# Attention times v moved to the transposes' PSUM banks from tile 8 on, zeros multiplied in front, constants in one load, and new orders on all engines

## The diff under test

1. From tile 8 on (`T_AV`), `av` writes into the two `P_T` banks, read as f32, and `aE` reads them there; `f0.4` and `f1.4` write into `P_C`. The waits on banks follow from one table for all banks (`before`, `free`).
2. `wu.n` on TensorE multiplies zeros n times (128x128x512, into `P_C`): 17 times ahead of the first transpose, and 4, 2 and 1 times among the first products. VectorE sets the zeros.
3. The identity matrix and gamma/beta come in one load at the front of SyncE's queue; epsilon and zero are set by GpSimd instead of loaded. Three loads on ScalarE's queue go.
4. All order strings are new; the pieces of one product may come in any order.

```diff
+T_AV = 8
+IN_C = {('f0', 4): 0, ('f1', 4): 1}
 PE_ORDER = """
-xnT.0 f0_0.0 xnT.1 f0_1.0 xnT.2 f0_0.1 xnT.3 f0_1.1 f0_0.2 f0_1.2 f0_2.2 f0_2.1 f0_3.2 f0_0.3 f0_1.3 f0_2.0 f0_3.0
+wu.17 xnT.0 xnT.1 f0_0.0 f0_1.0 f0_0.1 wu.4 f0_3.1 f0_1.1 f0_2.0 xnT.2 wu.2 wu.1 f0_2.1 xnT.3 f0_3.2 f0_3.0 f0_1.2
...
 ACT_ORDER = """
-sg.0 lnx.0 rsx.0 xnTe.0 lnx.1 lnx.2 rsx.1 rsx.2 sg.4 lnx.3 rsx.3 sg.1 lnx.4 rsx.4 xnTe.1 sg.5 xnTe.2 sg.2 xnTe.3 sg.3
+lnx.0 rsx.0 lnx.1 sg.0 rsx.1 sg.3 lnx.2 xnTe.0 sg.1 xnTe.1 rsx.2 sg.2 lnx.3 rsx.3 xnTe.2 lnx.4 rsx.4 xnTe.3 si0.0
...
 DVE_ORDER = """
-bn.0 agg.0 bn.1 xn.0 bn.2 agg.1 agg.2 bn.3 xn.2 agg.3 bn.4 xn.1 agg.4 wr.0 xn.3 xn.4 wr.1 wr.4 wr.3 wr.6 wr.2 wr.13
+bn.0 agg.0 bn.1 xn.0 agg.1 bn.2 agg.2 xn.1 bn.3 xn.2 agg.3 bn.4 xn.3 agg.4 wr.1 wr.6 wr.0 xn.4 wr.3 wr.4 wr.13 wr.2
...
 POOL_ORDER = """
-gs.0 wm.0 ws.0 wm.1 ws.1 wm.4 ws.4 wm.3 ws.3 wm.6 ws.6 wm.2 ws.2 wm.13 ws.13 wm.5 ws.5 wm.7 ws.7 dv0.15 wm.11 ws.11
+wm.1 ws.1 wm.0 ws.0 wm.6 gs.0 ws.6 wm.3 ws.3 wm.4 ws.4 wm.13 wm.2 ws.2 wm.7 ws.13 wm.11 wm.8 ws.7 wm.5 ws.5 dv0.15
...
 SP_ORDER = """
-x.0 stf.0 x.1 x.2 stf.4 x.3 x.4 stf.1 stq.0 stf.5 stf.2 stf.3 stq.1 stq.4 stf.6 stq.3 stf.7 stq.6 stq.2 stq.13 stq.7
+cg.0 x.0 stf.0 x.1 x.2 stf.3 stf.1 x.3 stf.2 x.4 stf.5 stq.1 stq.0 stq.6 stf.4 stf.6 stf.7 stq.3 stq.4 stq.13 stq.2
...
+        elif name == 'sc' or (name == 'av' and t < T_AV):
+            banks = ['c0', 'c1']
+        elif name == 'av':
+            banks = ['t0', 't1']
...
+        if k not in before:
+            before[k] = sorted({taken[b] for b in banks if b in taken})
+            taken.update({b: k for b in banks})
...
+        def av_half(t, r):
+
+            return P_C[:, r * 512:(r + 1) * 512] if t < T_AV else P_T[r][:, :].bitcast(F32)
...
+                if name == 'cg':
+                    sync.dma_start(out=eyegb[:, :], in_=eyegb_d).then_inc(eyegb_loaded, 16)
...
+            gpsimd.memset(cst[:, 0:1], EPS).then_inc(cst_set, 1)
+            gpsimd.memset(cst[:, 1:2], 0.0).then_inc(cst_set, 1)
...
+            vector.memset(g_sb[NG - 1][:, :], 0.0).then_inc(zero_set, 1)
...
-            scalar.dma_start(out=cst[:, :], in_=cst_d).then_inc(cst_loaded, 16)
-            scalar.dma_start(out=eye[:, :], in_=eye_d).then_inc(eye_loaded, 16)
-            scalar.dma_start(out=gb4[:, :], in_=gb4_d).then_inc(gb_loaded, 16)
...
+            def e_wu(n):
+                wait_zero(tensor)
+                for _ in range(n):
+                    ins = tensor.matmul(out=P_C[:, 0:512], lhsT=g_sb[NG - 1][:, 0:128], rhs=g_sb[NG - 1][:, 0:512],
+                                        start=True, stop=True)
+                return ins
...
-                free_c(('av', t))
+                free(('av', t))
...
-                            o = r * 512 + c * 64
-                            ins = tensor.matmul(out=P_C[w * 64:(w + 1) * 64, o:o + 64],
+                            ins = tensor.matmul(out=av_half(t, r)[w * 64:(w + 1) * 64, c * 64:c * 64 + 64],
```

More of the change, by code:

```diff
@@ new lines @@
+f0_2.2 f0_2.3 f0_1.3 f0_3.3 f0_0.2 f0_0.3 f1_1.1 xnT.4 f1_0.3 f1_2.3 f1_0.1 f1_1.3 f1_0.0 f1_1.2 f1_2.2 f1_3.0 f1_1.0
+f1_3.3 f1_0.2 f1.4 f1_2.1 f1_2.0 f1_3.2 f1_3.1 f0.4 q0.3 q0.0 q0.2 q0.1 q1.3 q1.0 q1.1 q1.2 qT.3 q1.4 q0.4 qT.0 k1.0
+qT.1 qT.2 k1.2 v0.1 k0.0 k0.2 k1.1 v0.4 kT.0 k0.4 kT.2 sc.0 v1.0 k1.3 qT.4 sc.2 k0.1 k1.4 v1.1 kT.1 k0.3 v0.0 sc.1
+xnT.5 kT.4 v1.2 v0.2 av.0 kT.3 q0.5 sc.3 k1.5 q1.5 av.1 p1.0 p0.0 f1.5 av.2 f0.5 sc.4 p1.1 v0.5 k0.5 p0.1 v1.4 v0.3
+p0.2 p1.2 sc.5 v1.5 v1.3 av.4 f0.6 v1.6 av.3 q1.6 q0.6 k0.6 k1.6 v0.6 p1.3 p0.4 k1.7 f1.6 p1.4 sc.6 p0.3 q1.7 k0.7
@@ new lines @@
+q0.7 v0.7 av.6 v1.7 f1.7 av.5 f0.7 p0.6 p1.6 q0.8 p0.5 p1.5 sc.7 q1.8 k0.8 k1.8 v0.8 f0.8 v1.8 f1.8 av.7 q0.9 q1.9
+sc.8 k0.9 k1.9 v0.9 f0.9 f1.9 p1.7 p0.7 q0.10 v1.9 q1.10 sc.9 av.8 k0.10 k1.10 v1.10 v0.10 p1.8 p0.8 f0.10 av.9 f1.10
+q0.11 sc.10 q1.11 k0.11 v0.11 v1.11 k1.11 p1.9 f0.11 p0.9 av.10 f1.11 q0.12 q1.12 k0.12 sc.11 v0.12 k1.12 f0.12 p1.10
+p0.10 f1.12 av.11 v1.12 q0.13 q1.13 v1.13 sc.12 k0.13 k1.13 k0.14 k1.14 v0.13 f1.13 av.12 q1.14 sc.13 v0.14 f0.13
+q0.14 p0.11 k0.15 q0.15 k1.15 v1.15 q1.15 sc.14 av.13 v1.14 p0.12 p1.11 v0.15 f0.14 p1.12 sc.15 av.14 f1.15 p0.13
@@ L54 @@
+f1.14 p0.14 PT.15 p1.14 av.15 p1.13 aT.15 f0.15 p0.15 p3.15 p2.15
 """
 ACT_ORDER = """
[L58 to L61 removed]
@@ L77 @@
-si1.14 PTe.15 si1.15 aTe.15 si0.15
+lnx.0 rsx.0 lnx.1 sg.0 rsx.1 sg.3 lnx.2 xnTe.0 sg.1 xnTe.1 rsx.2 sg.2 lnx.3 rsx.3 xnTe.2 lnx.4 rsx.4 xnTe.3 si0.0
+si0.1 sg.5 si0.2 si0.3 sg.4 sg.6 xnTe.4 sg.7 si1.3 si1.0 si1.4 si1.2 si1.1 si0.4 sq0.3 sq0.0 lq0.3 lq0.0 sq0.2 eq0.3
+sq0.1 eq0.0 lq0.2 eq0.2 lq0.1 eq0.1 sq1.3 lq1.3 sq1.0 lq1.0 eq1.3 eq1.0 sq1.1 sq1.2 lq1.1 sq1.4 lq1.2 eq1.1 lq1.4
+sq0.4 eq1.2 eq1.4 lq0.4 sk1.0 eq0.4 sk1.2 lk1.0 ek1.0 lnx.5 lk1.2 vE0.1 ek1.2 rsx.5 sk0.0 lk0.0 sk0.2 ek0.0 sk1.1
+lk0.2 lk1.1 ek0.2 vE0.4 kTe.0 ek1.1 sk0.4 kTe.2 ex1.0 ex0.0 vE1.0 lk0.4 ek0.4 sk1.3 lk1.3 ek1.3 sk0.1 ex0.2 ex1.2
@@ new lines @@
+lk0.1 ek0.1 sk1.4 kTe.1 vE1.1 lk1.4 sk0.3 ek1.4 lk0.3 ek0.3 vE0.0 kTe.4 ex0.1 ex1.1 xnTe.5 vE0.2 vE1.2 kTe.3 sq0.5
+ex1.3 ex0.3 lq0.5 sk1.5 eq0.5 sq1.5 lk1.5 ek1.5 lq1.5 eq1.5 si1.5 si0.5 ex0.4 ex1.4 vE0.5 sk0.5 lk0.5 ek0.5 vE1.4
+vE0.3 lnx.6 rsx.6 ex0.5 vE1.5 ex1.5 vE1.3 si0.6 lnx.7 sq1.6 vE1.6 rsx.7 lq1.6 sq0.6 lq0.6 eq1.6 sk0.6 eq0.6 lk0.6
+sk1.6 ek0.6 lk1.6 vE0.6 ek1.6 sk1.7 lk1.7 ek1.7 si1.6 lnx.8 rsx.8 ex0.6 ex1.6 sq1.7 sk0.7 lq1.7 eq1.7 lk0.7 sq0.7
+ek0.7 vE0.7 lq0.7 eq0.7 vE1.7 si1.7 si0.7 lnx.9 sq0.8 lq0.8 eq0.8 rsx.9 sq1.8 ex1.7 lq1.8 sk0.8 eq1.8 ex0.7 sk1.8
@@ new lines @@
+lk0.8 ek0.8 lk1.8 vE0.8 ek1.8 vE1.8 si0.8 si1.8 x.12 dv.8 sq0.9 lnx.10 x.11 lq0.9 sq1.9 rsx.10 eq0.9 ex0.8 ex1.8 sk0.9
+lq1.9 eq1.9 sk1.9 lk0.9 ek0.9 vE0.9 lk1.9 ek1.9 si0.9 si1.9 sq0.10 lnx.11 rsx.11 vE1.9 lq0.10 eq0.10 sq1.10 ex0.9
+lq1.10 sk0.10 eq1.10 dv.9 lk0.10 sk1.10 ex1.9 ek0.10 lk1.10 vE1.10 ek1.10 vE0.10 si0.10 si1.10 x.13 lnx.12 sq0.11
+rsx.12 sq1.11 lq0.11 eq0.11 ex0.10 ex1.10 sk0.11 lq1.11 eq1.11 vE0.11 lk0.11 ek0.11 lnx.13 dv.10 vE1.11 sk1.11 lk1.11
+x.14 ek1.11 si0.11 si1.11 rsx.13 sq0.12 dv.11 sq1.12 lq0.12 eq0.12 sk0.12 ex1.11 lk0.12 ex0.11 lq1.12 eq1.12 ek0.12
@@ new lines @@
+sk1.12 vE0.12 x.15 lk1.12 ek1.12 lnx.14 si0.12 si1.12 rsx.14 vE1.12 dv.12 sq0.13 lq0.13 sq1.13 lnx.15 eq0.13 lq1.13
+vE1.13 eq1.13 ex0.12 sk0.13 ex1.12 sk1.13 lk0.13 ek0.13 lk1.13 sk0.14 rsx.15 ek1.13 lk0.14 sk1.14 ek0.14 lk1.14 vE0.13
+ek1.14 si1.13 sq1.14 lq1.14 dv.13 ex1.13 vE0.14 eq1.14 si0.13 sq0.14 lq0.14 eq0.14 sk0.15 ex0.13 sq0.15 lk0.15 ek0.15
+sk1.15 lq0.15 eq0.15 vE1.15 lk1.15 ek1.15 sq1.15 ex1.14 vE1.14 ex0.14 lq1.15 eq1.15 dv.14 vE0.15 dv.15 si0.14 si1.15
+ex0.15 ex1.15 si1.14 PTe.15 aTe.15 si0.15
@@ new lines @@
+wr.8 wr.7 wr.11 wr.5 rq0.3 wr.14 rq0.0 wr.15 rq0.2 mq0.3 rq0.1 mq0.0 wr.9 mq0.2 rq1.3 mq0.1 rq1.0 wr.12 mq1.3 wr.10
+rq1.1 mq1.0 rq1.2 qTe.3 rq1.4 mq1.1 qTe.0 rq0.4 mq1.2 mq1.4 bn.5 rk1.0 mq0.4 qTe.2 agg.5 rk1.2 qTe.1 mk1.0 mk1.2 xn.5
+rk0.0 rk0.2 mk0.0 rk1.1 mk0.2 mk1.1 rk0.4 mx1.0 mx0.0 sm1.0 sm0.0 mk0.4 rk1.3 mx0.2 mk1.3 mx1.2 rk0.1 mk0.1 rcp.0
+qTe.4 sm0.2 rk1.4 sm1.2 rcp.2 mk1.4 rk0.3 mx1.1 mx0.1 mk0.3 sm0.1 sm1.1 rcp.1 aE1.0 aE0.0 mx1.3 rq0.5 mx0.3 sm1.3
+sm0.3 rk1.5 rcp.3 mq0.5 aE1.1 mk1.5 aE0.1 rq1.5 sb1.0 mq1.5 sb0.0 aE1.2 aE0.2 mx0.4 qTe.5 mx1.4 sb1.1 sm0.4 rk0.5
@@ new lines @@
+mk0.5 sb0.1 bn.6 agg.6 kTv.5 xn.6 sb0.2 sb1.2 mx0.5 sm1.4 mx1.5 rcp.4 sm0.5 sm1.5 rcp.5 aE1.4 aE0.4 bn.7 agg.7 aE0.3
+aE1.3 rq1.6 xn.7 rq0.6 mq1.6 rk0.6 mq0.6 rk1.6 mk0.6 mk1.6 bn.8 agg.8 sb1.3 sb0.4 rk1.7 qTe.6 kTv.6 sb1.4 mk1.7 mx0.6
+mx1.6 sb0.3 sm0.6 sm1.6 xn.8 rq1.7 rcp.6 rk0.7 mq1.7 mk0.7 rq0.7 aE1.6 aE0.6 mq0.7 kTv.7 aE0.5 aE1.5 bn.9 agg.9 sb1.6
+sb0.6 rq0.8 qTe.7 mq0.8 sb0.5 sb1.5 xn.9 mx1.7 rq1.8 mx0.7 bn.10 mq1.8 rk0.8 sm0.7 rk1.8 mk0.8 sm1.7 mk1.8 agg.10
+rcp.7 qTe.8 aE0.7 aE1.7 kTv.8 rq0.9 mx0.8 mx1.8 xn.10 rq1.9 mq0.9 sm1.8 rk0.9 mq1.9 mk0.9 rk1.9 bn.11 mk1.9 agg.11
@@ new lines @@
+sb1.7 kTv.9 sb0.7 sm0.8 rq0.10 qTe.9 rcp.8 xn.11 mq0.10 mx0.9 rq1.10 aE0.8 aE1.8 rk0.10 mx1.9 sm0.9 mq1.10 sm1.9
+rk1.10 mk0.10 mk1.10 bn.12 rcp.9 sb0.8 sb1.8 qTe.10 agg.12 aE0.9 aE1.9 kTv.10 mx0.10 rq0.11 mx1.10 xn.12 rq1.11 mq0.11
+sm1.10 rk0.11 mq1.11 mk0.11 bn.13 sm0.10 agg.13 rk1.11 rcp.10 sb1.9 qTe.11 mk1.11 sb0.9 aE0.10 aE1.10 kTv.11 bn.14
+rq0.12 xn.13 mq0.12 mx1.11 rk0.12 mx0.11 rq1.12 agg.14 sm1.11 mq1.12 mk0.12 rk1.12 mk1.12 sm0.11 rcp.11 sb1.10 kTv.12
+bn.15 sb0.10 aE0.11 aE1.11 qTe.12 rq0.13 agg.15 xn.14 rq1.13 mx0.12 mq0.13 mx1.12 sm0.12 mq1.13 rk0.13 rk1.13 mk0.13
@@ L102 @@
+sm1.12 rk0.14 mk1.13 rk1.14 qTe.13 rcp.12 mk0.14 mk1.14 aE1.12 kTv.13 aE0.12 rq1.14 xn.15 mx1.13 kTv.14 mq1.14 mx0.13
+rq0.14 sb0.11 sm1.13 mq0.14 sm0.13 rk0.15 rcp.13 rq0.15 mk0.15 rk1.15 mq0.15 qTe.14 mk1.15 mx1.14 rq1.15 mx0.14 aE0.13
+aE1.13 mq1.15 sb0.12 sm0.14 kTv.15 sm1.14 sb1.11 rcp.14 qTe.15 sb1.12 aE1.14 aE0.14 mx1.15 mx0.15 sm1.15 sb0.13 sm0.15
+rcp.15 bg1.15 sb0.14 sb1.14 aE0.15 aE1.15 sb1.13 bx1.15 bg0.15 bx0.15 pg0.15 pg3.15 ga0.15 pg2.15 ga3.15 ga2.15
 """
 POOL_ORDER = """
```

(146 more changed lines are left out.)

100 lines of the change are left out of this document (23 added, 77 removed).

## The computation

```python
def reference(x, W_qkv, ln_gamma, ln_beta, W_proj, b_proj, ffn_weight):   # x: 4 x 4096 x 1024
    xn = _layernorm(x, axis=-1)
    xw = xn.reshape(B * nw, 64, C)                       # windows of 64 tokens
    qkv = (xw @ W_qkv).reshape(B * nw, 64, 3, 16, 64)    # 16 heads of 64
    q = layernorm_per_head(q, ln_gamma, ln_beta); k = layernorm_per_head(k, ln_gamma, ln_beta)
    attn = softmax(einsum('bqhd,bkhd->bhqk', q * (8.0 / 64), k))
    s = einsum('bhqk,bkhd->bqhd', attn, v).reshape(...) @ W_proj + b_proj
    g = silu(einsum('bsi,oi->bso', xn, sign(ffn_weight)))
    return x + s * g
```

## The kernel as it stood

| | |
|---|---|
| time, median of 3 runs | 338.25 us (341.3, 338.25, 337.55) |
| span of the profiled execution, core 7 (its time by the device's clock was not kept apart) | 336.0 us |
| spans of the 8 cores | 332.5 to 336.1 us |
| TensorE busy | 306.2 us (91%) |
| VectorE busy | 238.4 us (71%) |
| ScalarE busy | 192.1 us (57%) |
| GpSimd busy | 107.7 us (32%) |
| TensorE idle ahead of its first matmul | 13.2 us |
| DMA, 0 to 10 us, 10 to 60 us: share of the 16 engines | 0.69, 0.99 to 1.00 |

### One profiled run, no edit

One profiled execution on the slowest core, in us unless ns is written; L12 is line 12 of the kernel. 1 busy time (PEld: TensorE's weight loads), 2 busy tenths in 40 slices (PEclk: granted clock), 3 DMA queues, 4 the chain that ended last, 5 costly groups with the idle time before them and its releaser, 6 DMA issues.

```text
span 336.0 us, 7937 instructions; the slowest of 8 cores (332.5 to 336.1 us)
## 1 busy us (share of the span) xinstructions
PE 306.2 (91%) x2456; PEld 142.9 (43%) x2456; DVE 238.4 (71%) x387; ACT 192.1 (57%) x370; POOL 107.7 (32%) x101
## 2 busy tenths in 40 slices
PE   0269999999999999999989999999899999999993
PEld 0143444445454434444434444444344444444442
DVE  1584599978769566777658778594929487776756
ACT  2478566448674534637535683829375676955530
POOL 0035889800002355055046005050502300112591
PEclk9999999999999999999999999999999999999999
DMA  6999999994144984772883867366866775635615
GB/s 187 301 338 337 324 336 194 197 168 89 26 64 95 171 184 118 171 160 90 183 201 97 187 111 166 103 127 172 127 174 88 96 185 97 74 64 117 131 67 191
DMA packets 77577, 52.99 MB, mean 158 GB/s; under 512 B 67424, under 2 KB 69728, under 8 KB 77024
## 3 DMA queue, kind: packets, MB, share of 16 engines
q1 hardware_dynamic: 74528, 44.58, 56.4%
q0 software_dynamic: 576, 4.19, 7.5%
q10 hardware_dynamic: 2432, 3.71, 4.1%
HBM read 29.92 MB, written 8.39 MB: 114 GB/s over the span
## 4 chain that ended last, share of the span: by engine, by line
PE 61%; DMA 12%; DVE 10%; issue 7%; ACT 3%; SPq 3%; POOL 2%; ACTq 1%; DVEq 0%; POOLq 0%
PE P_A L756 56%; DMA a_sb<-wqk 5%; DMA stage<-wqk 4%; DVE qkn L452 3%; DMA qT_sb<-qkn 2%; DVE sumsq L441 2%; DVE wmean_sb L515 2%; PE P_C L812 2%; PE P_C L781 2%; SPq L329 2%; DMA kT_sb<-qkn 1%; PE P_T L765 1%; ACT E_sb L641 1%; POOL wqkv_sb L399 1%; SPq L310 1%
## 5 line engine op out<-in xcount | busy, mean ns | idle before, releaser
L756 PE MATMUL P_A<-wqkv_sb,xnT 128*128 128x512 bf16 x768 | 174.1, 380 | 2.0 <-DVE qkn L452 1.0
L756 PEld LDWEIGHTS P_A<-wqkv_sb,xnT 128*128 128x128 bf16 x768 | 72.8, 98 | 88.7 <-issue 5.1
L408 POOL TENSOR_TENSOR s_bf<-s_bf,g_sb 128x512 bf16<-128x512 bf16 x30 | 35.0, 1171 | 187.3 <-DVE s_bf L509 173.1
L441 DVE TENSOR_REDUCE sumsq<-sq_sb 128x8 f32<-128x512 f32 x64 | 43.4, 679 | 32.5 <-ACT sq_sb L597 32.4
L756 PE MATMUL P_A<-wfs_sb,xnT 128*128 128x512 bf16 x256 | 60.5, 385 | 2.2 <-ACT xnT L590 1.2
L756 PE MATMUL P_A<-wproj_sb,at_sb 128*128 128x512 bf16 (+1 forms) x264 | 59.1, 373 | 1.0 <-ACT sq_sb L597 0.9
L597 ACT ACTIVATE sq_sb<-P_A 128x512 f32<-128x512 f32 x64 | 37.9, 592 | 29.5 <-PE P_A L756 25.5
L452 DVE TENSOR_TENSOR qkn<-P_A,rstd 128x512 bf16<-128x512 f32 x64 | 43.6, 683 | 4.3 <-ACT rstd L609 4.2
L756 PEld LDWEIGHTS P_A<-wproj_sb,at_sb 128*128 128x128 bf16 x264 | 25.0, 98 | 30.2 <-issue 3.2
L756 PEld LDWEIGHTS P_A<-wfs_sb,xnT 128*128 128x128 bf16 x256 | 24.4, 99 | 31.1 <-issue 4.2
L414 POOL TENSOR_TENSOR x_sb<-s_bf,x_sb 128x512 f32<-128x512 bf16 x30 | 35.5, 1190 | 3.2
(11 more groups left out here) (63 smaller groups left out, 219.1 us busy)
## 6 DMA issues: line engine op xcount, KB each, us to landing
y<-x_sb SPq DMA_DIRECT2D x15, 512.0 KB, 3.2
x_sb<-x SPq DMA_DIRECT2D x11, 512.0 KB, 5.4
x_sb<-x ACTq DMA_DIRECT2D x5, 512.0 KB, 5.0
wqkv_sb<-wv POOLq DMA_DIRECT2D x2, 1024.0 KB, 15.1
wproj_sb<-wproj POOLq DMA_DIRECT2D x2, 1024.0 KB, 15.7
stage<-wffnT SPq DMA_DIRECT2D x3, 512.0 KB, 11.7
...
```

Of the source, the lines that this page charges most:

```text
L408: ins = gpsimd.tensor_tensor(out=s_bf[t % 2][:, c], in0=s_bf[t % 2][:, c], in1=g_sb[t % NG][:, c], op=ALU.mult)
L441: return vector.tensor_reduce(out=sumsq[t % RS][:, i * 8:(i + 1) * 8], in_=sq_sb[slot_sq[(g, t)]][:, :].rearrange("p (h d) -> p h d", d=64 ...
L756: ins = tensor.matmul(out=P_A[bank_a[(n, t)]][:, 0:hi - lo], lhsT=src[:, k * 128:(k + 1) * 128], rhs=w[:, k * 512 + lo:k * 512 + hi], star ...
```

## On the chip

New time over old: 1.0137, so slower.

| | before | changed |
|---|---|---|
| time, median of 4 runs | 339.77 us | 343.87 us |
| ratio, 95% interval | | 1.0137 (1.0093 to 1.0182) |
| span of the profiled execution | 336.0 us (core 7) | 340.8 us (core 1; the execution took 342.32 us) |
| TensorE busy | 306.2 us | 313.1 us |

A forecast was written before the change was run, and what follows sets the result against it. It took q weights to bound the kernel up to 42 us, then TensorE, then a tail of small steps. Orders and head together gain about 2 us, tail unchanged: 338.25 - 2 = 336.3 us, range 333.3 to 339.3.

The forecast's parts named there:

- the banks gain nothing: From tile 8: separate banks for attention times v remove a wait of the next scores, but in an already full stretch.
- The new orders may recover about half of the 3.1 us ... and a little in other stretches: TensorE's idle time between 100 and 180 us is 3.1 us; recovering half, plus other stretches and head: about 2 us.
- the tail's chain stays, within half a microsecond: At the kernel's end: the chain of small steps keeps its length, within half a microsecond.
- the head, a gain of "0 to 1 us": Up to 42 us: TensorE reaches q work up to 2.9 + 2 us earlier, then waits for q0; gain 0 to 1 us.
- The wait for tile 1's norm: In the head: the new order of the norms should remove the 2.91 us wait ahead of tile 1.
- the zeros: In the head: they warm TensorE (eight transposes 1.01 us early, 0.61 later), but it then waits for the last q0 piece.
- The other side: Slower case: last q0 piece 1.5 us later, DMA transposes late by as much again; about 341.5 us; slower by over 1%: 0.10.

The follow-up runs named there:

- with the old head: Changed kernel with the orders of before up to the first attention times v (about 98 us), new orders behind, no zeros: 343.36 us, ratio to before 1.0120.
- with nine entries moved: Changed kernel with nine order entries moved: bank-freeing steps around tiles 11 and 12 forward, narrow tail product first again: 341.67 us, ratio to before 1.0068.

## Afterwards

### Why the prediction was wrong

It forecast 336.3 us, a gain, and gave slower by over 1% a chance of 0.10. The kernel became 1.4% slower (343.87 against 339.77 us). Below, the lag of TensorE at a point is the time so far less the useful work done so far, at full clock; it is read from the signal at the end of each entry, as the median of the eight cores.

**The main cause is the new orders.** With every order of before put back, no zeros, and the new banks and the single load of constants kept, the kernel took 340.95 us, a ratio of 1.0031 (0.9997 to 1.0064), against 1.0137 for the whole change. Exchanging only the orders behind the first 98 us cost 0.9% or 0.5%, depending on the head in front; exchanging the head 0.5% or 0.2%. Both halves cost, and which is the larger is not shown: by the median of the cores' spans it is 1.2 or 1.9 us for the part behind and 0.8 or 1.6 us for the head.

**Right: the banks gain nothing.** The prediction held that attention times v in banks of its own takes a wait away where TensorE is full anyway. With the old orders put back and the new banks and the load of constants kept, nothing was gained: the ratio of 1.0031 is on the slow side, and the median of the cores' spans was 336.6 against 335.5 us. A cost of about 1 us in one of these two parts is likely; the prediction had put both at nothing, and no run took them apart.

**Wrong, the step that failed: "The new orders may recover about half of the 3.1 us ... and a little in other stretches".** The prediction added up, from the profile, where TensorE idled and let the new orders only reduce that, by about half. Between 80 and 215 us of useful work they did so: 4.3 us lost in place of 5.7. But a stretch in which TensorE is busy for 40.00 of 40.00 us has nothing to win and everything to lose, and the prediction put no price on that. The clearest loss is at one q half of tile 12 and its PSUM bank. On VectorE the sum of squares and the scaling of a q half now stood behind the maxima and a sum of the tile before, and on ScalarE its logarithm behind two softmax exponentials. The time from that product to the release of its bank went from 3.59 to 6.72 us. Between that product and the one that takes its bank next stand three products, 5.2 us, and one set of scores, 0.4 us. The one that takes the bank, the gate's in tile 12, waited 1.2 us by the profile's rows and ended 1.37 us late by the signals, on every core; another waited 0.5 us in tile 11. Together the lag grew by 2.0 us there in place of 0.3 us. With the q half's steps moved forward, the release took 4.51 us, the 1.2 us wait went, and 0.4 us of it came back at the next product; that kernel, with a step of tile 11 and the order of the last stores moved as well, took 341.67 us. The other waits that the new orders brought were not moved one by one. The Trainium skill's page "PSUM — Partial Sum Buffer" says in its section "Engine vs sequencer instructions" that the queues of ScalarE, VectorE and GpSimdE are strict FIFO. By that an entry that waits holds all behind it, and this trace agrees: VectorE idled 0.39 us ahead of the scaling at 260.32 us, while the second sum of tile 11, whose exponentials had ended at 259.57 us, ran only at 263.78 us.

**Not priced at all: a wait can also cost clock.** Four kernels with the new orders behind 98 us (the changed one, without zeros, with the old head, with nine entries moved) were profiled on 32 cores. On five of them the granted clock fell to 1.2 GHz (0.50) between 100 us and the tail, each time behind an idle stretch of TensorE of 2.0 to 2.3 us; two more idle stretches of 2.3 us were not followed by a fall. On the 24 cores with the orders of before there it never fell. In the kernel with the old head, TensorE idled 2.24 us at this same gate product on three cores; its eight matmuls then took up to 3.35 us in place of 1.89, and it ended 3.1 to 3.9 us late in place of 1.4 us. The profiled execution of the changed kernel, its fastest of four, has no such fall there, so its trace cannot show how much of the 4.6 us this is.

**Wrong: "the tail's chain stays, within half a microsecond".** From TensorE's last product to the end it took 4.78 us before and 5.72 us after (medians; 4.69 to 5.16 and 5.67 to 6.04 us over the cores), and a median of 5.6 us or more in the three other kernels that kept the new order of the tail; with the orders of before behind 98 us it was 4.8 us again. VectorE ended 3.2 us behind the last product in place of 2.4 us. Putting the narrow projection product first again, with its steps and store, gave 0.23 us of the 0.94 back; the rest was not isolated.

**Wrong by its size and its sign: the head, a gain of "0 to 1 us".** The mechanism was named: TensorE is early and then waits for the last q0 piece, which is queued one piece later. The prediction took it for a tie. The piece landed at 38.7 us in place of 36.6 us and its folding ended at 42.9 us in place of 41.0 us. So the first q product ended at 45.1 us in place of 43.8 us, and two further waits of 1.1 us for gate weights came up on the way. The wait for tile 1's norm did not go either, it went from 2.91 to 2.04 us. Freeing the staging slot in front of that piece 2.9 us earlier let it be issued 1.4 us earlier, and it landed at 38.6 us all the same. That points to its place among the transfers. But with the old orders put back it was folded at 41.9 us, so about half of the 1.9 us is not shown to be the orders'.

**Open: the zeros.** The prediction let them end in the same wait as everything else in the head. Without them the kernel took 345.24 us, 1.4 us more than with them, and TensorE's lag at 35 us of useful work was 26.9 in place of 25.3 us; but the intervals overlap, and the median of the cores' spans is the same within 0.3 us (339.1 without, 339.4 us with them). That they are worth more than the prediction gave them is not shown. They are not the cause of the loss.

**The other side was seen and underpriced.** The way to a slower kernel that the prediction named had two parts, 341.5 us together. The first happened: a later q0 piece. The second, transposes by DMA that come later, did not: TensorE waited for them 0.9 us a core before and 0.4 us in the changed kernel (means of the eight cores). The waits that came were for banks released late by VectorE and ScalarE, and the time was 2.4 us short. Its chance of 0.10 was far too low for a change that rewrote the order of nearly 1,200 entries on five engines.
